# Feed-forward in three parts of the inner width: 7, 7 and 8 blocks in place of 8, 7 and 7

**Profiler page.** One profiled execution on the slowest core, in us unless ns is written; L12 is line 12 of the kernel. 1 busy time (PEld: TensorE's weight loads), 2 busy tenths in 40 slices (PEclk: granted clock), 3 DMA queues, 4 the chain that ended last, 5 costly groups with the idle time before them and its releaser, 6 DMA issues. The chain is left out here.

```text
span 2895.2 us, 56647 instructions; the slowest of 8 cores (2876.3 to 2895.2 us)
## 1 busy us (share of the span) xinstructions
PE 2158.1 (75%) x19743; PEld 1157.7 (40%) x19743; DVE 2505.3 (87%) x1899; ACT 1996.6 (69%) x2867; POOL 2389.6 (83%) x1674
## 2 busy tenths in 40 slices
PE   1278888998898897567666766777777677777767
PEld 1234444554443343333333333444444344444433
DVE  7889987997555787699999999999999899999991
ACT  7867765665322454688888888888888777777760
POOL 6788876776544365899999999999999999999990
PEclk9999999999999998698899988888888888999988
DMA  6635556887354434821111143122111712211104
GB/s 228 207 137 184 193 162 185 288 273 251 130 172 149 174 122 154 193 86 28 28 28 28 41 109 99 57 57 57 57 57 57 158 54 66 73 57 57 57 29 157
DMA packets 204082, 339.88 MB, mean 117 GB/s; under 512 B 56675, under 2 KB 114454, under 8 KB 203798
## 3 DMA queue, kind: packets, MB, share of 16 engines
q1 hardware_dynamic: 203798, 336.17, 37.6%
HBM read 234.06 MB, written 102.07 MB: 116 GB/s over the span
## 5 line engine op out<-in xcount | busy, mean ns | idle before, releaser
L1831 DVE TENSOR_TENSOR_SCAN s_hb<-s_ab,h_sb,s_psu 128x896 f32<-128x896 f32 x768 | 1529.2, 2060 | 70.3 <-PE s_psu L1610 63.4
L1872 POOL TENSOR_TENSOR s_hcb<-s_hb,s_Crep 128x896 bf16<-128x896 f32 x768 | 1427.0, 1897 | 29.2 <-DVE s_hb L1831 18.6
L1793 ACT ACTIVATE s_ab<-s_dt,A_sb 128x896 f32<-128x896 f32 x768 | 785.7, 1032 | 51.4 <-DVE s_hb L1831 50.8
L1610 PE MATMUL s_psu<-s_Bd,s_dxT 128*128 128x64 bf16 x10752 | 485.6, 201 | 350.2 <-DVE s_hb L1831 328.3
L1610 PEld LDWEIGHTS s_psu<-s_Bd,s_dxT 128*128 128x128 bf16 x10752 | 424.3, 103 | 621.5 <-issue 597.6
L1620 PE MATMUL s_psy<-s_hcb,eye_sb 128*128 128x512 bf16 (+1 forms) x1536 | 467.8, 397 | 40.3 <-POOL s_hcb L1872 38.2
L446 POOL TENSOR_TENSOR w_x<-w_x,w_sml 128x1024 f32<-128x1024 f32 (+1 forms) x152 | 281.4, 1851 | 154.4 <-DVE w_sml L520 146.9
L490 DVE SCALAR_TENSOR_TENSOR w_x<-w_big,w_x 128x1024 f32<-128x1024 f32 (+1 forms) x304 | 348.4, 1146 | 21.1 <-ACT w_big L723 15.6
L439 POOL TENSOR_TENSOR w_q<-w_x,w_sml 128x1024 bf16<-128x1024 f32 (+1 forms) x152 | 281.3, 1851 | 50.3 <-DVE w_x L490 47.2
L555 PE MATMUL f_psg<-wall,f_xq 128*128 128x448 bf16 (+1 forms) x1008 | 227.2, 369 | 49.2 <-ACT f_h L678 49.2
L571 PE MATMUL f_psd<-wall,f_hqT 128*128 128x512 bf16 x924 | 222.8, 382 | 47.9 <-DVE f_r L506 47.9
(11 more groups left out here) (113 smaller groups left out, 2844.5 us busy)
## 6 DMA issues: line engine op xcount, KB each, us to landing
racc<-f_r SPq DMA_DIRECT2D x63, 512.0 KB, 5.6
w_xl<-x_own SPq DMA_DIRECT2D x42, 512.0 KB, 4.7
f_r<-racc SPq DMA_DIRECT2D x42, 512.0 KB, 6.3
sxc<-c_xc SPq DMA_DIRECT2D x48, 448.0 KB, 2.6
s_xct<-sxc SPq DMA_DIRECT2D x48, 448.0 KB, 4.7
f_xq<-sxq SPq DMA_DIRECT2D x63, 256.0 KB, 5.8
s_ymt<-sym SPq DMA_DIRECT2D x28, 512.0 KB, 5.8
s_skw<-sskw SPq DMA_DIRECT2D x48, 256.0 KB, 4.8
```

Source lines behind the costliest of these rows:

```text
L1610: mi = pe.matmul(ps_u[k % 2][:, tb * 64:(tb + 1) * 64], dxT[w % 2][:, tb, :], Bd[:, n, tb % 2, tb // 2, :], start=True, stop=True)
L1793: act.activation(out=ab[k % 4][:, 0:width(w)], in_=dtile[w % 2][:, 0:width(w)], func=AF.Exp, scale=A_sb[:, col:col + 1])._wait_ge(s_ex.sem ...
L1831: v.tensor_tensor_scan(hb[k % 4][:, 0:width(w)], ab[k % 4][:, 0:width(w)], ps_u[k % 2][:, 0:width(w)], h0_sb[:, col:col + 1], ALU.mult, AL ...
L1872: pool.tensor_tensor(hcb[k % 4][:, 0:wd], hb[k % 4][:, 0:wd], Crep[:, n, 0:wd], ALU.mult)._wait_ge(s_h.sem, k + 1).then_inc(s_hc.up())
```

**Starting point.**

- time, median of 3 runs: 2894.39 us (2888.99 to 2944.22)
- the profiled execution, its time and its span: 2896.57 us, 2895.2 us (core 2)
- even cores 0, 2, 4, 6 (21 own tiles): 2888.8, 2895.2, 2885.8, 2882.1 us
- odd cores 1, 3, 5, 7 (11 own tiles, 21 before them): 2881.6, 2876.3, 2878.0, 2879.4 us
- busy over the span, core 2: PE 75%, DVE 87%, ACT 69%, POOL 83%
- down matmuls (L571), whole span: 924, 222.8 us busy
- transposes of the chains (L588), whole span: 1,158, 98.7 us busy

**Computes.**

```python
def fp4_linear(x, w):
    xq = fp4_quant_dequant(x)      # blocks of 16 along the last dim: max|x|/6 is the scale,
    wq = fp4_quant_dequant(w)      # values rounded to 0, .5, 1, 1.5, 2, 3, 4, 6 times the scale
    return jnp.einsum('bsk,nk->bsn', xq, wq)

def _L0_ffn_ref(x, w_gate, w_up, w_down):       # x (4, 4096, 1024), inner width 2816
    gate = fp4_linear(x, w_gate)
    y = fp4_linear(x, w_up)
    h = jax.nn.silu(gate) * y
    return fp4_linear(h, w_down)

xn = _layernorm(x, axis=-1)
x = x + attn_ref(xn, ...) + _L0_ffn_ref(xn, w_gate, w_up, w_down)   # attn_ref: selective scan
```

**Patch.** The 22 blocks are dealt to the parts as 7, 7 and 8. The list of chains follows from it: 22 weight chains in place of 24 stand ahead of the first H, 24 in place of 22 are spread over the units of the second part, and 22 over those of the first part as before. The units of the first part become 896 wide in place of 1,024, and those of the third part 1,024 in place of 896; the down weights' chains take the width of their part. The places in SBUF are the same: the first part now leaves an eighth of its place unused. The totals of chains, units and matmul columns do not change.

```diff
     def quantise_and_feed(NO, NPRE, wall, pj):
         NT, NU = NO + NPRE, 3 * NO
-        PARTS = ((0, 8), (8, 7), (15, 7))
+        PARTS = ((0, 7), (7, 7), (14, 8))
         MID = 21 * 1024
```

**Predicted.** On the cores with 21 own tiles, VectorE was taken to limit the first part and TensorE to pace the third; -14.5 - 10 - 8 + 6 + 35 gave about +9 us, so 2903 us, between 2888 and 2919.

**Outcome.** The kernel now needs 0.69% more time.

| | before | after |
|---|---|---|
| time, median of 18 runs | 2892.69 us | 2907.86 us |
| ratio after/before, 95% interval | | 1.0069 (1.0045 to 1.0093) |
| spans of the even cores 0, 2, 4, 6 | 2888.8, 2895.2, 2885.8, 2882.1 | 2902.3, 2900.4, 2905.2, 2903.1 us |
| spans of the odd cores 1, 3, 5, 7 | 2881.6, 2876.3, 2878.0, 2879.4 | 2891.0, 2892.5, 2887.7, 2886.3 us |

The account below looks back on a forecast made before the run.

Parts of the forecast that it names:

- all five terms of that stage: Quantise-and-feed stage, first 950 us or so, cores with 21 own tiles: -14.5 - 10 - 8 + 6 + 35, about +9 us.
- as small a sum as I had said: Other cores, with 11 units to a part: predicted to move by a similar small sum.
- The second part, forecast +6: Second part: two more chains and eight wider ones, 12 us of VectorE work, half of it showing: +6 us.
- The third part, forecast +35: Third part: each of its 21 units grows by 1.7 us of TensorE matmuls, with nothing to hide them: +35 us.
- the rival that I named as the strongest: Third part: ScalarE and VectorE round trip paces units; they grow 0.7 us, not 1.7; costs 15 us, time 2883 us.
- The first part's 16 units, forecast -10: First part, 16 units beside token chains: VectorE is the limit, narrower units save it 0.6 us each: -10 us.
- Ahead of the first unit, forecast -14.5: Before the first unit: two chains at 5.4 us leave, -11; eight narrower at about 0.45 us each, -3.5.
- The last five units of the first part, forecast -8: First part's last five units: near TensorE's pace, narrower gate, up and down matmuls save 1.7 us a unit: -8 us.

**Why the prediction was nearly right, and which terms were wrong.**

The kernel became 15 us slower (2907.9 against 2892.7 us); I had forecast 9 us more, 2903 us. The plan of the sum held: the stretch ahead of the first unit and the first part gain, the second and third lose, and what follows the feed-forward is unchanged (+0.3 us). But all five terms of that stage were mis-sized, by 3 to 17 us: the losses came out 9 us larger than forecast and the gains 3 us larger, so that the total came near by luck. The cores with 11 own tiles moved by 10.6 us in the profiled executions (mean span 2878.8 to 2889.4 us), as small a sum as I had said.

- **The main cause of the loss.** On the cores with 21 own tiles the change won 35.6 us up to the end of the first part (-9.4, -21.6 and -4.6). The second part then lost 22.8 us and the third 27.4 us with its end (+24.2 and +3.2). About 13 to 15 us of the second part's loss is no work at all, and that is as much as the whole kernel lost: two single weight chains, one in each of two units, broke the rhythm in which a unit is exactly two chains long (its own and one weight chain). With the same chains in the same order, but the two extra ones behind the part's last unit on all cores, the kernel took 2896.4 us, level with the kernel before (ratio 1.0008, 0.9997 to 1.0018; the kernel before took 2895.8 us in the same comparison).
- **The second part, forecast +6, measured +22.8: the step that failed.** I priced two more chains by their VectorE work and let half of it hide. But a chain is also a round of the loop that orders all engines. One extra round puts the first and second half of the next units' gate and up matmuls next to each other, without the down matmuls between them that hide SiLU; the second gate then waits 1.5 to 1.7 us for it, and the four units behind took 11.2 to 13.1 us each in place of 10.56. With both chains in one unit, which keeps the rhythm, the part took 242.4 us in place of 257, and with both behind its last unit 243.9 (mean of the four even cores). Against the 234.3 us of before, the two chains and the eight wider ones cost 8 to 10 us where the rhythm holds: that much of the forecast's 12 us of VectorE work showed, and not half. The kernel before, with one chain merely moved by seven units and no work added, lost 17 to 21 us in this part on the even cores and took 2914.6 us in place of about 2896.
- **The third part, forecast +35, measured +27.4 with the end.** The forecast was 1.7 us a unit, paced by TensorE; the measured growth of a steady unit is 1.24 (10.69 to 11.93 us). TensorE's own growth was over-priced: the 0.25 us for a 512-wide matmul came from a stretch that held 50 us at a granted clock of 0.90, and in steady stretches it takes 0.236 us of busy time. The timeline gives the pace itself: a group of eight such matmuls starts 1.73 us ahead of the next group (857.78 to 859.51 us), 0.216 us for each. The Trainium skill's page "TensorE: Matmul & The Clock Gate", in its part on what happens when a matmul is issued, gives a spacing of 216 ns for 512 columns at full clock; the trace agrees. And only one stretch of the unit, which grew from 6.25 to 7.11 us, is TensorE's; the other, from 4.44 to 4.82 us, is VectorE's (sum, rounding, product). With one of the eight blocks left out of the third part's down matmuls the unit shrank by 0.22 us, one matmul of the two, because the other one stood in VectorE's stretch. So the rival that I named as the strongest, a pace set by the round trip, was right for a third of the unit's growth (0.38 of 1.24 us).
- **The first part's 16 units, forecast -10, measured -21.6.** I counted VectorE's narrower work, 0.6 us a unit, and took the engine as full. The work was priced rightly (0.66 us measured), but the engine was not full: in every unit it waited 0.65 us for SiLU. Narrower halves removed that wait altogether, so a unit went from 15.09 to 13.77 us.
- **Ahead of the first unit, forecast -14.5, measured -9.4.** I took two chains at 5.4 us each, the mean over one window (100 to 150 us), and 3.5 us for eight narrower ones. The two chains were worth 4.7 us each if all of the gain is theirs; what the narrower ones brought was not measured by itself.
- **The last five units of the first part, forecast -8, measured -4.6.** These units have no steady rhythm: they took 8.2 to 13.8 us each. Why the gain was half of the forecast was not isolated.
- **Left open:** on the cores with 11 own tiles, where a unit brings two weight chains, putting the extra ones last shortened the second part by only 5 us (168.5 to 163.5 on core 1) and the third part by 5.6 us. That the rhythm there has three chains to a unit fits this, but it was not tested by itself.

**What to carry to other kernels.**

In a loop that staggers the stages of a unit over rounds, a piece of work is priced by the rounds that it adds and by what they shift, not only by its time on the busiest engine; look at which stages share a round before and after. Keep the number of rounds per unit constant, or put irregular pieces together where the rhythm changes anyway: moving two of 152 chains was worth 11 us here (2907.9 to 2896.4). And a wait of 0.65 us in a unit, on an engine that is 95% busy, was worth as much here as the work that was saved on it (0.66 us): look for it in the group's idle column before calling the engine full.

**What was not expected of the hardware.**

The odd cores' time behind the feed-forward differed by more than the effects of some of these edits, with the same instructions there: 2168 to 2172 us in the profiled execution with the change, 2174 to 2182 us in the one with the chains paired on the even cores alone. This was no accident of one execution: the span of the slowest odd core has a median of 2894.6 us over 15 executions with the change and 2900.6 us over ten with the chains paired, though the odd cores' program is the same in both. The two kernels were not timed side by side, and no run tests why. That, and the single extra chains that the odd cores kept, is why that run's whole time showed so little of the even cores' gain, and why the stretches of one stage, not the whole time, carry the verdicts above.
